# Batch statistics folded per turn, and a column load cut in pieces, in a two-layer graph network

### What does this kernel compute?

```python
def _L0(x, ...):                       # x: 100000 x 128, 25000 edges
    messages = x[src] + relu(edge_attr @ We + be)
    h = (1.0 + epsilon) * x + segment_sum(messages, dst, num_segments=x.shape[0])
    h = relu(_batchnorm(h @ W1 + b1, g1, beta1))     # mean and variance over all nodes
    h = relu(_batchnorm(h @ W2 + b2, g2, beta2))
    return h
def _L1(x, ...):
    norm = deg_inv_sqrt[row] * deg_inv_sqrt[col]
    return segment_sum(norm[:, None] * x[col], row, num_segments=n) @ W.T + b
x = x + _L0(relu(_layernorm(x)), ...)
x = x + _L1(relu(_layernorm(x)), ...)
```

### What was edited?

The buffer of triples becomes a ring of one turn, followed by a region of one triple for each of the 16 turns and the triples of the last two blocks. After the sixth block of a turn VectorE aggregates that turn's 72 columns, multiplies mean and variance by (1, 6144), and writes the two products beside a count of 6144 that was set once at the start; the next turn writes over the ring. The aggregate at the end of a pass reads 108 columns. The load of the inverse roots is cut: twelve blocks and the last block ahead of the second pass, then five blocks after each of the steps 6 to 23 of the queue's loop, of which three turns are now unrolled.

```diff
-        stat = sb("stat", [P, 2 * (NB - 1) + C, 6])
+        RING, FOLDS, REST = 2 * B, TURNS // 2, 2 * (NB - TURNS * B - 1) + C
+        stat = sb("stat", [P, RING + FOLDS + REST, 6])
+        folds = flat(stat)[:, 6 * RING:6 * (RING + FOLDS)].rearrange("p (t c) -> p t c", c=3)
+        turn_mv = sb("turn_mv", [P, 2]); weight = sb("turn_weight", [P, 2])
...
+                        dve.memset(folds[:, :, 0:1], float(B * BN))
+                        dve.memset(weight[:, 0:1], 1.0)
+                        dve.memset(weight[:, 1:2], float(B * BN))
...
-        def stat_slices(k, y):
+        def stat_slices(i, u, y):
+            if isinstance(i, int) and B * i + u == NB - 1:
+                return [(RING + FOLDS + REST - C + c, y[:, c * P + SEEN:(c + 1) * P]) for c in range(C)]
+            first = RING + FOLDS if isinstance(i, int) and i == TURNS else 0
+            return [(first + 2 * u + h, y[:, h * BANK:(h + 1) * BANK]) for h in range(2)]
...
+        def fold(dve, i, taken, folded):
+            fresh = folds[:, bass.ds(i, 1), 1:3].rearrange("p a c -> p (a c)")
+            dve.wait_ge(taken, B * (i + 1))
+            dve.sem_inc(dve_go, 1)
+            dve.bn_aggr(turn_mv[:, :], flat(stat)[:, 0:6 * RING]).then_inc(folded, 1)
+            dve.wait_ge(folded, 2 * i + 1)
+            dve.tensor_tensor(fresh, turn_mv[:, :], weight[:, :], ALU.mult).then_inc(folded, 1)
+            dve.wait_ge(folded, 2 * i + 2)
...
-            link(dve.bn_aggr(mvt[:, 0:2], flat(stat)), 1)
+            link(dve.bn_aggr(mvt[:, 0:2], flat(stat)[:, 6 * RING:6 * (RING + FOLDS + REST)]), 1)
...
+        FIRST, EACH, SPREAD = 12, 5, 4
+        ROOT_LOADS = 2 + -(-(NB - 1 - FIRST) // EACH)
...
-                    take_stats(dve, k, y1_home(k)).then_inc(p1_bn, 1)
+                    take_stats(dve, k // B, k % B, y1_home(k)).then_inc(p1_bn, 1)
+                    if k % B == B - 1:
+                        fold(dve, k // B, p1_bn, p1_fold)
...
+                    if isinstance(i, int) and 0 < i < SPREAD:
+                        roots(FIRST + EACH * (k - B), FIRST + EACH * (k - B + 1))
+
+                def roots(lo, hi):
+                    hi = min(hi, NB - 1)
+                    if lo < hi:
+                        sp.dma_start(inv_root[:, lo:hi, :], dis_tab[lo * BN:hi * BN, :].rearrange("(k p c) a -> p k (c a)", p=P, c=C)).then_inc(columns, 16)
...
-                sp.dma_start(inv_root[:, 0:NB - 1, :], dis_tab[0:(NB - 1) * BN, :].rearrange("(k p c) a -> p k (c a)", p=P, c=C)).then_inc(columns, 16)
+                roots(0, FIRST)
                 sp.dma_start(inv_root[:, NB - 1, :], dis_tab[TAIL:N, :].rearrange("(p c) a -> p (c a)", c=C)).then_inc(columns, 16)
-                steps(sp, NB, B, load, 2)
+                steps(sp, NB, B, load, 2, SPREAD)
...
-                    take_stats(dve, k, psum[u % 3]).then_inc(p2_bn, 1)
+                    take_stats(dve, i, u, psum[u % 3]).then_inc(p2_bn, 1)
+                    if u == B - 1:
+                        fold(dve, i, p2_bn, p2_fold)
...
-                dve.wait_ge(columns, 16 * 2)
+                dve.wait_ge(columns, 16 * ROOT_LOADS)
```

More of the change, by code:

```diff
@@ L69, in preln_gin_then_gcn @@
     CHUNKS = 3
+    TURNS = NB // B
     LAG = 4
@@ L161, in preln_gin_then_gcn @@
         bn_t = sb("bn_t", [P, 2])
-        stat = sb("stat", [P, 2 * (NB - 1) + C, 6])
+        RING, FOLDS, REST = 2 * B, TURNS // 2, 2 * (NB - TURNS * B - 1) + C
+        assert TURNS % 2 == 0 and NB > TURNS * B
+        stat = sb("stat", [P, RING + FOLDS + REST, 6])
+        folds = flat(stat)[:, 6 * RING:6 * (RING + FOLDS)].rearrange("p (t c) -> p t c", c=3)
+        turn_mv = sb("turn_mv", [P, 2]); weight = sb("turn_weight", [P, 2])
         need = sb("need", [1, NG], i32)
@@ L662, in preln_gin_then_gcn, with take_stats @@
             ln_sp, ln_pool, ln_dve, ln_act, ln_pe = layer_norm_and_messages(edge_scope)
-        def stat_slices(k, y):
[L666 to L671, removed]
+        def stat_slices(i, u, y):
[3 more added lines that the diff above has]
+            return [(first + 2 * u + h, y[:, h * BANK:(h + 1) * BANK]) for h in range(2)]
+        def take_stats(dve, i, u, y):
+            for n, part in stat_slices(i, u, y):
                 m = dve.bn_stats(kept(stat, n), part)
             return m
+        def fold(dve, i, taken, folded):
[6 more added lines that the diff above has]
+            dve.wait_ge(folded, 2 * i + 2)
         bn_chain = sem("bn_chain"); bn_root = sem("bn_root")
@@ L742, in x2_rows @@
             return t.rearrange("p (c w) -> p c w", w=W)
+        FIRST, EACH, SPREAD = 12, 5, 4
+        ROOT_LOADS = 2 + -(-(NB - 1 - FIRST) // EACH)
+        assert FIRST + EACH * (SPREAD - 1) * B >= NB - 1
         def load_x(sp, k):
@@ L754, in preln_gin_then_gcn @@
         a_dis = sem("a_dis"); a_half = sem("a_half"); a_clear = sem("a_clear"); a_turned = sem("a_turned"); a_out = sem("a_out"); a_copied = sem("a_copied")
-        p1_in = sems("p1_in", B); p1_tp = sem("p1_tp"); p1_hT = sem("p1_hT"); p1_y = sem("p1_y"); p1_bn = sem("p1_bn")
+        p1_in = sems("p1_in", B); p1_tp = sem("p1_tp"); p1_hT = sem("p1_hT"); p1_y = sem("p1_y"); p1_bn = sem("p1_bn"); p1_fold = sem("p1_fold")
         p1_ev = sem("p1_ev"); p1_out = spilt_sems("p1_out")
@@ L1064, in scatter_and_first_pass @@
             return sync_program, gpsimd_program, vector_program, scalar_program, tensor_program
-        p2_z = sem("p2_z"); p2_y = sem("p2_y"); p2_bn = sem("p2_bn")
+        p2_z = sem("p2_z"); p2_y = sem("p2_y"); p2_bn = sem("p2_bn"); p2_fold = sem("p2_fold")
         def second_pass(scope):
```

### What did one profiled run look like?

One profiled execution on the slowest core, in us unless ns is written; L12 is line 12 of the kernel. 1 busy time (PEld: TensorE's weight loads), 2 busy tenths in 40 slices (PEclk: granted clock), 3 DMA queues, 4 the chain that ended last, 5 costly groups with the idle time before them and its releaser, 6 DMA issues.

```text
span 1829.6 us, 25745 instructions
## 1 busy us (share of the span) xinstructions
PE 1354.3 (74%) x6474; PEld 848.1 (46%) x6474; DVE 1283.7 (70%) x4658; ACT 1165.4 (64%) x2008; POOL 1215.8 (66%) x1005
## 2 busy tenths in 40 slices
PE   2755655559999999997899887777777676767660
PEld 0122323326688555554344344444444566666660
DVE  5999999976685644445677755454455899999960
ACT  3999999988964667765677666555556444444430
POOL 6666665746888886677674004656673588888887
PEclk9986666669999999998999999999999799999995
DMA  6999999974558999988766489999999465656553
GB/s 222 373 352 340 341 343 333 312 202 71 72 97 209 344 334 342 331 313 278 197 201 205 160 351 415 393 409 408 409 408 391 129 96 88 96 89 96 88 66 33
DMA packets 197799, 454.48 MB, mean 248 GB/s; under 512 B 44768, under 2 KB 96624, under 8 KB 191428
## 3 DMA queue, kind: packets, MB, share of 16 engines
q1 hardware_dynamic: 120398, 399.87, 60.0%
q0 software_dynamic: 75264, 52.35, 19.8%
q10 hardware_dynamic: 2016, 0.92, 0.2%
HBM read 285.58 MB, written 167.44 MB: 248 GB/s over the span
## 4 chain that ended last, share of the span: by engine, by line
PE 23%; DMA 23%; DVE 21%; issue 4%; ACT 3%; POOL 2%; SPq 2%; ACTq 0%; DVEq 0%; POOLq 0%
DMA work<-y_feature_major 9%; PE psum L1107 9%; DMA rows<-out_dram 6%; DMA out_dram<-big 6%; PE psum L1004 5%; PE psum L269 4%; PE psum L961 3%; POOL out_dram L1244 2%; DVE work L249 2%; DVE work L1325 2%; DVE m_st L1278 2%; DVE rows L1325 2%; DVE work L1274 2%; DVE rows L1312 2%; DVE work L1312 2%
## 5 line engine op out<-in xcount | busy, mean ns | idle before, releaser
L201 POOL DMA_INDIRECT out_dram<-big,places x196 | 317.9, 1622 | 110.8 <-issue 79.9
L1232 POOL DMA_INDIRECT big<-out_dram,dst_i x196 | 201.8, 1030 | 251.0 <-issue 216.9
L1244 POOL DMA_INDIRECT out_dram<-big,places x196 | 312.2, 1593 | 71.5 <-issue 50.6
L1421 PE MATMUL psum<-work,w 128*128 128x512 f32 x392 | 203.4, 644 | 89.8 <-ACT work L1365 89.7
L499 POOL DMA_INDIRECT big<-in_x_dram,src_i x196 | 192.3, 981 | 101.4 <-issue 64.1
L714 POOL DMA_INDIRECT norm<-inv_sqrt_degree,src_i x196 | 185.1, 944 | 71.5 <-issue 65.5
L1253 DVE TENSOR_SCALAR work<-work,cols 128x1024 f32<-128x1024 f32 x98 | 74.8, 763 | 182.4 <-ACT work L1373 182.3
L1004 PE MATMUL psum<-work,w 128*128 128x512 f32 x392 | 184.4, 593 | 0.2 <-ACT work L1055 0.2
L1107 PE MATMUL psum<-work,w 128*128 128x512 f32 x392 | 172.5, 603 | 15.6 <-ACT work L1097 15.6
L1365 ACT ACTIVATE work<-work,bn_t,bn_s 128x1024 f32<-128x1024 f32 x66 | 81.8, 1239 | 148.5 <-DMA work<-y_feature_major 147.4
L672 DVE BATCH_NORM_STATS2 stat<-psum 128x512 f32 (+2 forms) x202 | 126.9, 671 | 52.9 <-PE psum L1107 52.9
(11 more groups left out here) (189 smaller groups left out, 3092.0 us busy)
## 6 DMA issues: line engine op xcount, KB each, us to landing
work<-y_feature_major SPq DMA_DIRECT2D x132, 512.0 KB, 5.4
rows<-out_dram SPq DMA_DIRECT2D x98, 512.0 KB, 6.1
rows<-in_x_dram SPq DMA_DIRECT2D x98, 512.0 KB, 12.0
out_dram<-big SPq DMA_DIRECT2D x73, 528.0 KB, 13.9
y_feature_major<-work SPq DMA_DIRECT2D x66, 512.0 KB, 5.3
big<-in_x_dram SPq DMA_DIRECT2D x50, 512.0 KB, 8.0
n_x<-in_x_dram SPq DMA_DIRECT2D x48, 512.0 KB, 7.5
out_dram<-big SPq DMA_DIRECT2D x24, 1024.0 KB, 5.5
```

The source lines that it names most:

```text
L201: pool.indirect_dma_start(out=table[:, :], out_offset=bass.IndirectOffsetOnAxis(ap=dest[:, t:t + 1], axis=0), in_=flat(msgs)[:, t * D:(t + ...
L1232: pool.indirect_dma_start(out=edge_rows[:, g * J + j, :], out_offset=None, in_=out[:, :], in_offset=bass.IndirectOffsetOnAxis(ap=dst_i[:, ...
L1244: pool.indirect_dma_start(out=out[:, :], out_offset=bass.IndirectOffsetOnAxis(ap=dest[:, n:n + 1], axis=0), in_=edge_rows[:, n, :], in_off ...
L1421: m = nc.tensor.matmul(psum[u % 2][:, h * BANK:(h + 1) * BANK], w2[:, :], feats[u % 2][:, h * BANK:(h + 1) * BANK], start=True, stop=True)
```

### How long did it take before?

| what | us |
| --- | --- |
| median of 3 runs | 1827.97 (1826.74 to 1828.25) |
| the profiled execution's own time | 1831.28 |
| its span | 1829.6 |
| VectorE busy | 1283.7 (70%) |
| TensorE busy | 1354.3 (74%) |
| matmuls of the second pass (392) | 172.5 |
| the two aggregates | 5.625 and 5.626 |

### Did it help?

Faster: a run takes 0.52% less time than it did.

| | before | after |
| --- | --- | --- |
| median, us | 1827.97 (5 runs, 1825.8 to 1828.44) | 1817.55 (5 runs, 1817.27 to 1818.3) |
| ratio | | 0.9948, 95% interval 0.9936 to 0.9959 |
| span of the profiled execution, us | 1829.6 | 1815.6 |
| first aggregate to second aggregate, us | 187.0 | 178.1 |
| second aggregate to the first key load of the last stage, us | 385.2 | 382.2 |

The change won 10.4 us, 0.57%; by its interval between 7.5 and 11.7 us. The two spans differ by more than the medians do: the profiled execution of before took 1831.28 us, longer than any of the five timed, and 1.6 us of the difference lie ahead of the first aggregate.

A forecast was written before the change was run, and what follows sets the result against it. One chain around both batch norms sets the end: last statistics, aggregate, square root, first ReLU, then second-pass matmuls paced by TensorE. 5.1 + 4.7 + 1.8 + 4.1 - 0.5 = 15.2 us won, so 1812.8 us, range 1806 to 1821.

The forecast's parts named there:

- the term for the first batch norm: Before the second pass: the first aggregate reads 108 columns in 0.50 us, not 1212 in 5.63, so normalisation is ready 5.1 us earlier.
- the closed gap: Second pass, ahead of the seventh block: TensorE's gap from 875.06 to 879.76 closes, 4.7 us.
- the faster matmuls behind it: Second pass: the slow restart after an idle, 0.517 us a matmul against 0.435, goes; about 1.8 us in all.
- let the hold shrink with the blocks: Queue in the second pass: with 12 root blocks first, the next y1 load issues near 861, landing before about 869.
- The second aggregate: Second normalisation: the square root, behind a ReLU ending at 1042.78, starts then instead of 1046.89; about 4.1 us won.
- let the third pass shift as a whole: Third pass, behind the second normalisation: it starts earlier and shifts as a whole.
- The folds: Sixteen per pass, about 0.3 us plus small hops each; one block of VectorE slack should hide them; charged 0.5 us in all.
- The feared starving of the y1 loads: Queue: seventeen root pieces starve y1 loads for three turns; at 1.2 us extra each, 20 us lost, about 1833 us; slower 0.04.

### Why was the prediction right in direction and too large?

The prediction was 1812.8 us, 15.2 us won, with 1806 to 1821 as the range; measured were 1817.55 us, 10.4 us won. The mechanism held for the load and for the second batch norm, and the term for the first batch norm was mis-sized, because a wait behind it was not seen.

**The main cause of the gain is the load: 6.5 us of the 11.6 us that the traces show; the shorter aggregates make up the rest.** The second pass takes the nodes in blocks, six to a turn: ScalarE applies the batch norm and a ReLU to the block's y1 (the first product, most of it loaded from HBM), and TensorE multiplies it by W2. The inverse roots, wanted only in the third pass, were loaded in one piece ahead of the y1 loads of the second turn, and the queue was held 14.7 us; ScalarE then idled 5.48 us ahead of the seventh block and TensorE 4.7 us. With the load in pieces alone, both aggregates still reading 1212 columns, the kernel took 0.9956 of its time (0.9940 to 0.9972), and the stretch between the aggregates fell by 6.2 us. In the changed kernel the matmuls of the second pass, from the first to the last, took 170.7 us instead of 177.2.

The prediction had put the closed gap and the faster matmuls behind it at 4.7 + 1.8 = 6.5 us. The sum was right, its split less so. The 1.8 us were worked out from the 24 matmuls behind the idle stretch at the first block, 12.41 us (0.517 each) against 368 in 160.09 us (0.435 each); that gives 2.0, and that slow start is still there, with a granted clock of 0.50 after and 0.53 before. The one that went is at the seventh block: 5 matmuls in 3.84 us at a granted clock of 0.56, where the same stretch later ran at 1.00. At 39 matmuls in the next 16.40 us, 5 would take 2.1 us, so it cost about 1.7 us (an estimate); that the two were alike was luck. The Trainium skill, page "TensorE: Matmul & The Clock Gate", section "What's actually happening", says that the throttled state is the default and activity releases it; the trace agrees, with 0.56 right behind the gap and 1.00 from 883.60 us on. Nor is the gap itself steady: in a second trace of the unchanged kernel it was 2.9 us, the matmuls on both sides of it ran at a granted clock of 0.93 where the first trace has 1.00, and the stretch between the aggregates came out the same (187.2 us).

**The load's price lies in its short runs, and only part of the 14.7 us is its own.** It is 97 blocks of 128 runs of 32 bytes, 397 KB. Its own issue took 0.62 us; the 14.70 us are those of the next load in the queue, 4 KB for the last block. The windows of before tell what the DMA engines did meanwhile (the last two figures are DMA share and GB/s):

```profile
862.00:864.00 2.00, 1.35 (x2) 0.83 (x3) 0.00 (x0) 1.73 (x2) 1.57 (x2) 0.50 1.00 388
...
868.00:870.00 2.00, 2.00 (x6) 0.93 (x5) 1.35 (x3) 1.24 (x1) 1.39 (x3) 1.00 1.61 57
870.00:872.00 2.00, 2.00 (x6) 0.84 (x5) 1.58 (x3) 1.57 (x2) 1.51 (x2) 1.00 1.72 52
```

From 860 to 866 us they moved some 350 to 390 GB/s: three loads of x, issued from 857.2 to 858.2 us, were still on their way and landed 9.2 to 10.6 us after issue. The slow stretch comes behind that. The Trainium skill, page "DMA: Bandwidth & Descriptors", section "Specifications", asks for transfers of at least 512 B for full rate; the trace agrees, with 52 to 57 GB/s while the short runs passed against 388 with the long rows ahead of them. With only twelve blocks ahead of it the 4 KB load was held 5.12 us still. The prediction let the hold shrink with the blocks and had the seventh block's y1 load issued near 861 us, landing in time; it was issued at 863.51, 10.9 us behind the aggregate's start, and came 0.57 us late. Over three traces of each kind the hold was 14.0 us behind 97 blocks and 5.2 behind 12, so about 4 us (an estimate, by a straight line) do not depend on the roots at all.

**The step that failed is the first aggregate, put at 5.1 us.** Its duration was right: 5.63 us became 0.64. But the first ReLU needs two things, the scale and shift and its own y1 block, and the second was now the later one: that load could start only after the last store from its buffer, 0.4 us ahead of the aggregate, and took 4.77 us. So the first ReLU moved from 7.1 us behind the aggregate's start to 4.5, and 2.7 us were won where the prediction had 5.1. The wait was not in the rows of before, because the aggregate covered it; but the load's issue was there to be read, with the aggregate at 854.21:

```profile
853.81 3.37 SPq L729 DMA_DIRECT2D work<-y_feature_major  x4
```

The four loads of that row took 4.5 to 6.5 us from issue to landing, so the first could not land before 858.3 us, 4.1 us behind the aggregate's start. With the load in pieces and only the first statistics unfolded again, the ReLU was back at 7.1 us and the second aggregate came 3.5 us later, 2.6 of them by the ReLU.

**The two parts depend on each other, which the prediction summed as if they did not.** With the short aggregates alone, and the roots again in one load, the first aggregate's gain was nearly lost: the first ReLU was 2.8 us early, the seventh block still waited for the queue, 6.35 us instead of 5.48 and 3.71 in two traces of before, and between the aggregates 1.0 us was won. That kernel took 0.9984 of its time (0.9969 to 0.9998). With both parts the kernel won 9.0 us there (187.1 to 178.1): 2.7 at the first ReLU and 6.5 in the matmuls, less 0.2 at the last fold.

**The second aggregate, put at 4.1 us**, shortened the way to the first normalised block by 4.4 us (7.09 to 2.73), held by the ReLU ahead of the square root, as forecast. The prediction then let the third pass shift as a whole. At its end 2.6 us of the 4.4 are left in the changed kernel, 3.1 in the one with the roots in one load and 3.6 in the one with the first statistics unfolded. Whether the third pass gives about 1.2 us back (379.0 us on average with a short second aggregate, 377.8 with the long one) or this is its spread (two traces of the same kernel differ by 0.9) stays open.

**The folds, an aggregate of one turn's statistics and a product, put at 0.5 us in all**, cost little: 0.48 us for 72 columns (forecast 0.3) and 0.16 for the product, once in six blocks, under matmuls that did not stop. The statistics waited for them 8.1 us in all in the second pass, out of VectorE's slack; only the last fold shows in the time, as 0.2 us more between the last matmul and the aggregate.

**The feared starving of the y1 loads did not come.** The prediction's way to a slower kernel was that the seventeen pieces hold up the y1 loads between them, at 1.2 us extra a piece. The waits of ScalarE in the second pass after (engine, line, waited for, us in total, times, longest):

```profile
ACT work L1128 <- PE psum L1138: 47.1, 95, 1.9
...
ACT work L1128 <- DMA work<-y_feature_major: 4.8, 3, 3.5
```

It waits for y1 three times, and 4.2 of the 4.8 us are the first two blocks. The third wait, 0.57 us, is the seventh block's, whose load left the queue at 863.51, before the first of the seventeen pieces (863.98). Behind it ScalarE never waited for y1, and each piece kept the queue 0.43 to 0.93 us.

In sum, the traces hold 9.0 us between the aggregates and 2.6 us behind the second (384.7, the mean of both traces of before, to 382.2), 11.6 us against the 10.4 of the medians, which is within their interval (7.5 to 11.7). Of the 3.6 us between that and the forecast 15.2, the first aggregate's term lacks 2.4 and the second's 1.5 by the end of the third pass, and the folds cost 0.3 less than charged.

### What carries over to other kernels?

Shortening the last thing that a step waits for pays only down to the second last: before pricing a long instruction on the path, list everything that the next step needs and when each arrives, also what the long instruction now covers. A load that is wanted late and made of short runs does not belong ahead of loads that are wanted now; in pieces between them it cost no wait that the trace shows. And see which line a long row of the queue belongs to: here it was a 4 KB load held up by what was issued ahead of it, and a part of that hold stayed when the long load was cut. When two changes act on the same stretch, one ahead of a stall and one on the stall, ask for each what it is worth without the other.

### What did the runs show of the hardware?

The issue of a load of 128 runs of 32 bytes was held 13.5 to 14.7 us behind 12416 such runs and 5.1 to 5.5 us behind 1536, in three traces each and with the same y1 and x loads ahead of both; the issue of the 12416 runs itself took 0.4 to 0.7 us. So a long row of the queue can stand for the loads ahead of it.

The aggregate's time was a straight line in the columns that it reads: 0.64 us for 108 and 5.63 for 1212 make 4.52 ns a column, and from that line 72 columns should take 0.48 us, which is what they took. A fixed part of 0.15 us is left, so a share by columns (0.50 us for 108) is a little low.

Stages that the change touched little or not at all moved from trace to trace by as much as its single terms: the first aggregate started between 852.7 and 857.2 us in the six traces, and the stretch from the key load to the end took 401.1 to 404.4 us, with no order by what was changed. Stage lengths between marks were far steadier (187.0 and 187.2 us in the two traces of before) and could tell theories apart that the medians could not.
